# A sandwich layer on eight cores: the time-step product of blocks 3 to 7 as seven half-size products a pair of output tiles

### Which function is being tuned?

```python
xz = layernorm(x) @ W_in.T
u, z = split(xz, 2)
u = silu(conv3(u) + conv_b)                 # depthwise, along the sequence
delta = softplus(u @ W_dt.T)                # the time-step product
dA = exp(delta @ (-exp(A_proj)).T)
dBu = (delta @ B_proj.T) * u
xs[t] = dA[t] * xs[t-1] + dBu[t];  d[t] = d[t-1] + u[t] * xs[t]
y = (xs @ C_proj) * z * d
x = x + layernorm(y @ W_out.T)
out = x + layernorm(layernorm(x) @ W[idx] + b[idx])
```

### Which lines change?

In blocks 3 to 7 the 16 output tiles of the time-step product are taken as eight pairs. A pair (256 outputs, 2048 inputs, 512 columns) is a two-by-two product of halves (of outputs, of inputs, of the two sequences), and Strassen's form computes it with seven half-size products and sums of operands and results. `forms` makes the sums of weights once in the first phase, in 16 further ring slots stored to `s_f`; `u_forms` makes the sums of inputs on GpSimd into `act[1]`; `q_copy` and `q_add` join the products. A phase of these blocks loads 28 tiles for the product instead of 16. The fourth quarter of the output projection moves to the end of the u stage, and the fourth feed-forward quarter to the end of the time-step stage. The diff, cut:

```diff
+def phase_tiles(ph):
+    out = []
+    for tag, j in plain_tiles():
+        if ph >= 2 and tag == "D":
+            continue
+        if ph >= 2 and (tag, j) == ("A", 0):
+            out += [("Q", e) for e in range(28)]
+        out.append((tag, j))
+        if ph == 0 and tag == "D" and j % 2 == 1:
+            out += [("S", j - 1), ("S", j)]
+    return out
+OLD = {x: i for i, x in enumerate(plain_tiles())}
+TILES = [(ph, tag, j) for ph in range(NPH) for tag, j in phase_tiles(ph)]
+NTILES = len(TILES)
+N = {x: n for n, x in enumerate(TILES)}
...
+def q_bank(p, i):
+    return {1: (2, 7)[p % 2], 2: 3, 6: 3, 3: 4, 4: 4, 5: 5, 7: 5}[i]
+Q_ORDER = (1, 2, 3, 6, 5, 7, 4)
+Q_HALF = {1: 0, 6: 0, 2: 1, 3: 0, 4: 1, 5: 0, 7: 1}
...
+            def q_product(it, p, i):
+                u, x = q_pair(it, p), 7 * q_pair(it, p)
+                if i == 1:
+                    if p == 0:
+                        e.wait_ge(v_conv, 32 * it + 32)
+                    else:
+                        e.wait_ge(a_s1, u - 1)
+                elif p > 0 and i in (2, 3, 5):
+                    e.wait_ge(v_q, 4 * (u - 1) + {2: 1, 3: 3, 5: 4}[i])
+                d, k = p // 2, {1: 0, 2: 0, 3: 1, 6: 1, 5: 2, 7: 2, 4: 3}[i]
+                n = N[it - 1, "Q", 7 * d + (k if p % 2 == 0 or k == 3 else 4 + k)]
+                if i in (1, 3, 5) or (i == 4 and p % 2 == 0):
+                    wait_weights(e, n)
+                half = {1: 0, 2: 1, 3: 0, 6: 1, 5: 0, 7: 1, 4: p % 2}[i]
+                w = wslot(n)[:, half * HT:(half + 1) * HT]
+                dst = bank(q_bank(p, i))[:, Q_HALF[i] * T:(Q_HALF[i] + 1) * T]
+                src, o = {1: (ud[it], 0), 2: (ud[it], 2 * T), 3: (ud[it], 3 * T),
+                          5: (act[1], 0), 7: (act[1], T),
+                          6: (act[1], 2 * T), 4: (act[1], 3 * T)}[i]
+                for k in range(8):
+                    if p == 0 and i < 4:
+                        e.wait_ge(a_u, 16 * it + 2 * k + (1 if i == 1 else 2))
+                    elif p == 0 and i == 6:
+                        e.wait_ge(g_t, 8 * (it - 3) + k + 1)
+                    c = e.matmul(dst, w[:, k * 128:(k + 1) * 128],
+                                 src[:, k * 2 * NW + o:k * 2 * NW + o + T],
+                                 start=(k == 0), stop=(k == 7))
+                c.then_inc(pe_q, 1)
...
                         u_unit(2, m)
                 else:
                     for m in range(16):
-                        if m % 4 == 0:
+                        if m in (0, 4, 8):
                             wo_tile(it - 1, m // 4)
                         u_unit(it, m)
-                for m in range(16):
+                    wo_tile(it - 1, 3)
+                for m in range(16 if ph < 2 else 0):
                     if ph == 1:
                         if m in (2, 4):
...
-                        ff_tile(it - 1, m // 3 - 1)
+                            dt_unit(b, m, n)
+                for p in range(8 if ph >= 2 else 0):
+                    if p in (2, 3, 4):
+                        ff_tile(it - 1, p - 2)
+                    if p in (1, 2, 3, 5):
+                        h_tile(it - 1, (1, 2, 3, 5).index(p))
+                    for i in Q_ORDER:
+                        q_product(it, p, i)
+                if ph >= 2:
+                    ff_tile(it - 1, 3)
                 for m in range(16):
-                    n = n0 + 24 + 2 * m
+                    n = N[ph, "A", m]
                     if ph == 1:
                         if m in (1, 3, 5, 7):
...
+            def forms(p):
+                a, b = (wslot(N[0, "D", 2 * p + i]) for i in (0, 1))
+                c, d = (wslot(N[0, "S", 2 * p + i]) for i in (0, 1))
+                for x in (("D", 2 * p), ("D", 2 * p + 1)):
+                    wait_weights(e, N[0, x[0], x[1]])
+                for i in (0, 1):
+                    wait_free(e, N[0, "S", 2 * p + i])
+                s1, s3, s2, s4 = d[:, 0:HT], d[:, HT:2048], c[:, HT:2048], c[:, 0:HT]
+                e.tensor_tensor(s1, b[:, 0:HT], b[:, HT:2048], op=ALU.add).then_inc(v_form, 1)
+                e.tensor_tensor(s3, a[:, 0:HT], b[:, 0:HT],
+                                op=ALU.subtract).then_inc(v_form, 1)
+                e.wait_ge(v_form, 4 * p + 1)
+                e.tensor_tensor(s2, s1, a[:, 0:HT], op=ALU.subtract).then_inc(v_form, 1)
+                e.wait_ge(v_form, 4 * p + 3)
+                e.tensor_tensor(s4, a[:, HT:2048], s2, op=ALU.subtract).then_inc(v_form, 1)
+            def q_add(it, p, i):
+                u = q_pair(it, p)
+                f, uv = q_sums(p), q_uv(p)
+                e.wait_ge(pe_q, 7 * u + (4, 6, 7, 6)[i - 1])
+                if i == 1:
+                    e.wait_ge(a_s1, u + 1)
+                    if p >= 2:
+                        e.wait_ge(a_ln, u - 1)
+                    elif p == 0:
+                        e.wait_ge(a_u, 16 * it + 16)
+                    e.tensor_tensor(f[:, 0:2 * T], bank(q_bank(p, 2)), twice(q_s1(p)),
+                                    op=ALU.add).then_inc(v_q, 1)
+                elif i == 2:
+                    e.wait_ge(v_q, 4 * u + 1)
+                    e.tensor_tensor(uv, bank(q_bank(p, 5)), twice(f[:, 0:T]),
+                                    op=ALU.add).then_inc(v_q, 1)
+                elif i == 3:
+                    e.wait_ge(v_q, 4 * u + 2)
+                    e.tensor_tensor(f[:, 2 * T:4 * T], bank(q_bank(p, 3)), uv,
+                                    op=ALU.add).then_inc(v_q, 1)
+                else:
+                    e.tensor_tensor(f[:, 4 * T:5 * T], bank(q_bank(p, 5))[:, 0:T], uv[:, T:2 * T],
+                                    op=ALU.add).then_inc(v_q, 1)
...
+                    for m in range(12, 16):
+                        taps(it, m)
                     if ph == NPH - 1:
                         bias_parts()
-                    for g in range(4):
-                        ff_stats(it - 1, g)
-                        o_sum(it - 1, g)
+                    wo_stats(it - 1, 3)
+                    h_sum(it - 1, 3)
+                    for p in range(8):
+                        if p in (2, 3, 4):
+                            ff_stats(it - 1, p - 2)
+                        q_add(it, p, 1)
+                        if p == 0:
+                            h_stats(it - 1, 3)
+                        q_add(it, p, 2)
+                        q_add(it, p, 3)
+                        q_add(it, p, 4)
+                        if p in (2, 3, 4):
+                            o_sum(it - 1, p - 2)
+                    ff_stats(it - 1, 3)
                 for m in range(16):
...
+            def q_copy(it, p):
+                u = q_pair(it, p)
+                e.wait_ge(pe_q, 7 * u + 1)
+                if p >= 2:
+                    e.wait_ge(v_q, 4 * (u - 2) + 1)
+                elif p == 0:
+                    e.wait_ge(a_u, 16 * it + 16)
+                e.activation(q_s1(p), bank(q_bank(p, 1))[:, 0:T],
+                             AF.Identity).then_inc(a_s1, 1)
+            def q_softplus(it, p):
+                u = q_pair(it, p)
+                f = q_sums(p)[:, T:5 * T]
+                e.wait_ge(v_q, 4 * u + 4)
+                e.activation(f, f, AF.Exp).then_inc(a_ex, 1)
+                e.wait_ge(a_ex, u + 1)
+                e.activation(dl[it][:, 2 * p * NW:(2 * p + 2) * NW], f, AF.Ln,
+                             bias=1.0).then_inc(a_ln, 1)
...
+                for p in range(9 if ph >= 2 else 0):
+                    if p in (1, 2, 3, 5):
+                        h_turned(it - 1, (1, 2, 3, 5).index(p))
+                    if p < 8:
+                        q_copy(it, p)
+                    if p > 0:
+                        q_softplus(it, p - 1)
+                    if p in (1, 3):
+                        h_norm(it - 1, 2 + p // 3)
+                    if p in (3, 4, 5):
+                        ff_norm(it - 1, p - 3)
+                if ph >= 2:
+                    ff_norm(it - 1, 3)
                 for m in range(16):
...
+            def u_forms(it, j):
+                g = 8 * (it - 3) + j
+                x = ud[it][:, 2 * j * NW:(2 * j + 2) * NW].rearrange("p (s t) -> p s t", s=4)
+                t = act[1][:, 2 * j * NW:(2 * j + 2) * NW]
+                e.wait_ge(a_u, 16 * it + 2 * j + 2)
+                e.tensor_tensor(t[:, 0:2 * T].rearrange("p (s t) -> p s t", s=2),
+                                x[:, 1:4:2, :], x[:, 0:2, :],
+                                op=ALU.subtract).then_inc(g_q, 1)
+                e.wait_ge(g_q, 2 * g + 1)
+                e.tensor_tensor(t[:, 2 * T:3 * T], t[:, T:2 * T], x[:, 0, :],
+                                op=ALU.add).then_inc(g_q, 1)
+                e.wait_ge(g_q, 2 * g + 2)
+                e.tensor_tensor(t[:, 3 * T:4 * T], x[:, 2, :], t[:, 2 * T:3 * T],
+                                op=ALU.subtract).then_inc(g_t, 1)
...
-                    norm(2, c + 1)
-                    norm(3, c + 1)
```

(154 more changed lines are left out.)

149 lines of the change are left out of this document (62 added, 87 removed).

### What does the profiler show before the change?

One profiled execution on the slowest core, in us unless ns is written; L12 is line 12 of the kernel. 1 busy time (PEld: TensorE's weight loads), 2 busy tenths in 40 slices (PEclk: granted clock), 3 DMA queues, 4 the chain that ended last, 5 costly groups with the idle time before them and its releaser, 6 DMA issues.

```text
span 2614.4 us, 37482 instructions; the slowest of 8 cores (2610.3 to 2614.4 us)
## 1 busy us (share of the span) xinstructions
PE 2582.5 (99%) x13168; PEld 1272.3 (49%) x13168; DVE 1288.8 (49%) x1962; ACT 578.5 (22%) x838; POOL 356.5 (14%) x756
## 2 busy tenths in 40 slices
PE   7999999999999999999999999999999999999998
PEld 5544444446444455444554445544455444554443
DVE  6305564326347544375444745447453564545624
ACT  6542210004321014300142002420024100241002
POOL 2101111102112101120011200012001120001102
PEclk9999999999999999999999999999999999999999
DMA  8987759953435743557435573355733557244440
GB/s 203 219 221 186 194 142 196 199 128 87 156 135 177 199 142 103 183 169 208 134 101 183 167 223 108 121 177 164 231 103 116 185 153 236 95 130 161 152 154 33
DMA packets 119817, 416.69 MB, mean 159 GB/s; under 512 B 16340, under 2 KB 16340, under 8 KB 117588
## 3 DMA queue, kind: packets, MB, share of 16 engines
q1 hardware_dynamic: 106820, 373.93, 44.6%
q0 software_dynamic: 12816, 40.38, 10.5%
HBM read 395.35 MB, written 58.74 MB: 174 GB/s over the span
## 4 chain that ended last, share of the span: by engine, by line
PE 96%; DMA 1%; DVE 1%; ACT 1%; issue 1%; POOL 0%; SPq 0%; DVEq 0%; ACTq 0%; POOLq 0%
PE ps L589 17%; PE ps L629 17%; PE ps L603 17%; PE ps L616 16%; PE ps L642 9%; PE ps L443 9%; PE ps L554 7%; PE ps L489 4%; DMA wr<-s_w 1%; PE ps L472 1%; PE ps L509 1%; DMA act<-x 0%; DVE xs L819 0%; ACT xs L1235 0%; DVE xs L822 0%
## 5 line engine op out<-in xcount | busy, mean ns | idle before, releaser
L589 PE MATMUL ps<-act,wr 128*128 128x512 bf16 x2048 | 451.1, 379 | 0.0
L629 PE MATMUL ps<-act,wr 128*128 128x512 bf16 x1792 | 399.0, 379 | 0.0
L603 PE MATMUL ps<-act,wr 128*128 128x512 bf16 x1536 | 347.2, 379 | 0.5 <-DMA wr<-s_w 0.5
L616 PE MATMUL ps<-act,wr 128*128 128x512 bf16 x1536 | 347.2, 379 | 0.0
L589 PEld LDWEIGHTS ps<-act,wr 128*128 128x128 bf16 x2048 | 199.5, 98 | 235.2 <-issue 0.5
L968 DVE TENSOR_TENSOR db<-ps,act 128x512 f32<-128x512 f32 x128 | 88.4, 691 | 389.2 <-PE ps L616 389.2
L629 PEld LDWEIGHTS ps<-act,wr 128*128 128x128 bf16 x1792 | 175.0, 98 | 211.5
L616 PEld LDWEIGHTS ps<-act,wr 128*128 128x128 bf16 x1536 | 150.3, 98 | 181.2
L603 PEld LDWEIGHTS ps<-act,wr 128*128 128x128 bf16 x1536 | 150.0, 98 | 181.0 <-issue 1.0
L642 PE MATMUL ps<-xnT,wr 128*128 128x512 bf16 x1024 | 233.9, 380 | 0.0
L554 PE MATMUL ps<-xnT,wr 128*128 128x258 bf16 x2000 | 229.9, 273 | 3.5 <-DVE xs L822 3.0
(11 more groups left out here) (126 smaller groups left out, 2202.1 us busy)
## 6 DMA issues: line engine op xcount, KB each, us to landing
wr<-s_w SPq DMA_DIRECT2D x480, 512.0 KB, 3.4
s_w<-wr SPq DMA_DIRECT2D x80, 512.0 KB, 7.7
wr<-wst POOLq DMA_DIRECT2D x64, 512.0 KB, 9.5
h<-x SPq DMA_DIRECT2D x32, 512.0 KB, 5.0
o<-h SPq DMA_DIRECT2D x31, 512.0 KB, 4.9
h<-wst SPq DMA_DIRECT2D x11, 1024.0 KB, 6.4
x<-x SPq DMA_DIRECT2D x22, 512.0 KB, 5.7
x<-xt SPq DMA_DIRECT2D x40, 256.0 KB, 5.8
```

Of the source, the lines that this page charges most:

```text
L589: i = e.matmul(bank(dt_bank(it, m)), wt(n, k), mt(ud[it], k), start=(k == 0), stop=(k == 15))
L603: i = e.matmul(bank(A_BANK[j % 3]), wt(n, k), mt(dl[it], k), start=(k == 0), stop=(k == 15))
L616: i = e.matmul(bank(B_BANK[j % 3]), wt(n, k), mt(dl[it], k), start=(k == 0), stop=(k == 15))
L629: i = e.matmul(bank(A_BANK[c_ring(it, m)]), wt(n, k), mt(xh[it], k), start=(k == 0), stop=(k == 15))
```

### What were the times without the change?

| | |
|---|---|
| time, median of 3 (lowest, highest) | 2615.65 us (2614.35, 2618.23) |
| span of the profiled execution, slowest core (all cores) | 2614.4 us (2610.3 to 2614.4) |
| mean granted TensorE clock, median of die 0 and die 1 | 0.999, 0.999 |
| busy: TensorE, VectorE, ScalarE, GpSimd | 2582.5, 1288.8, 578.5, 356.5 us |
| chain that ended last: TensorE's share | 96% |
| time-step stage of block 4 (1010 to 1081 us): DMA share, rate | 0.48, 149 GB/s |
| TensorE's longest waits in the whole span | 11.4 us on the first layer norms, 3.0 us on the convolution |

### Did it help?

Slower: a run takes 2.9% more time than it did.

The changed kernel took 2693.4 us (median of 4, 2690.2 to 2695.0) against 2615.7 us (median of 3, 2614.4 to 2618.2): the ratio is 1.029, with a 95% interval of 1.028 to 1.031. It is 78 us slower, outside the range of 2598 to 2650. All times here are medians of the fast executions: now and then one takes some per cent longer, whatever the kernel (of the kernel before a fourth one, 2684.4 us), and these are left out.

A forecast was written before the change was run, and what follows sets the result against it. The prediction took TensorE to bound the kernel where the change acts. From 2616 us it took 31 saved on products, added 37 of waits and 3 for sum tiles: 2625 us, range 2598 to 2650.

The forecast's parts named there:

- the direction: Whole kernel: slower, with a chance of 0.60, against 0.27 for faster and 0.13 for the same.
- The price of the products: Time-step product: 448 matmuls of 256 columns take 48.3 to 50.0 us a block instead of 55.2, saving 6.2.
- The chain in the time-step stage: After pair 3 starts, the third feed-forward quarter waits about 3 us; with later pairs, 7.4 us a block, 37 over five.
- pair 5 by nearly 3: Time-step stage, one pair later: the same chain, 10.0 us against 7.4 for pair 5's second product, costs nearly 3 more.
- a remainder of 1.5: Time-step stage, pairs 5 and 6: what remains of the later chain costs about 1.5 us a block.
- its own sums of rows: Time-step stage: step times added from profile rows, 8.9 us against 6.1, then 10.0 against 7.4, then about 1.5.
- The sum: Whole kernel: 2616 us before, less 31 on products, plus 37 of waits and 3 for sum tiles, gives 2625.
- everything else hides behind TensorE: Where the change acts: TensorE's rows follow without a gap, 216 ns per 512-column matmul, 112 ns per 258-column one.
- pure cover: Stage changes: the moved fourth projection and feed-forward quarters save nothing, as TensorE didn't wait there, but cover the new sums' latency.
- 3 us to forming and storing 16 sum tiles: First stage: forming and storing 16 sum tiles of weights costs some 3 us in all.

### Why the prediction had the direction and missed the size

**The main cause.** The change is slower because its new work was put into the lists of GpSimd, VectorE and ScalarE ahead of small steps that TensorE waits for. With GpSimd's list reordered in the u stage alone the kernel took 2662 us, with VectorE's output sums put one pair later alone 2649, with both 2621, against 2693 with neither and 2616 before: order alone is 73 of the 78 us. As the product itself saves 31 us, some 109 us were lost in all; of the rest, 17 us went when the sum tiles of weights were left out as well.

**The price of the products was right.** The prediction took 108 to 112 ns for a matmul of 256 columns and a saving of 6.2 us a block. The trace has 109.3 ns, 49.0 us instead of 55.2, a saving of 6.2 us; with the output sums put later the time-step stage of blocks 3 to 6 took 64.6 to 64.9 us (core 6) where 70.9 stood before. In the Trainium skill, "TensorE: Matmul & The Clock Gate", section "Back-to-back issue gap", the warm gap of an isolated matmul is N/2.4 + 2.5 ns, which makes an estimate of 109.2 ns for 256 columns; the trace agrees with it, in a stream of matmuls (109.3).

**The chain in the time-step stage was right, and its cost too small.** The prediction followed the order of the lists: the third feed-forward quarter waits behind copy, softplus, layer norm, activations and output sum, by about 3 us, pair 5 by nearly 3, pairs 5 and 6 by a remainder of 1.5. The trace of block 3 has 2.65 us, then 2.58 + 0.66, then 0.46 + 0.66: 7.0 us of waiting against 7.4 forecast (its own sums of rows, 2.8, 2.6 and 1.5, make 6.9). Over the five blocks the waits are 35 us. But what the chain cost is 53 us, not 37: five blocks at 75.2 us are 376 us, and five times the 64.6 us that TensorE has to do are 323. The sum had no term for what runs behind a wait: the feed-forward's matmuls were busy 109.4 us instead of 101.3 and the products' 259.0 instead of 250.3 (with the output sums put later), 17 us more for the same work. After the 2.65 us wait the granted clock was a mixture of 1.2 and 2.4 GHz in each of the five blocks (0.66 to 0.69 over the next 5 us), so that 16 feed-forward matmuls took 5.15 to 5.30 us instead of 3.62; after the 2.58 us wait it was so in blocks 5 to 7 and stayed at 1.00 in blocks 3 and 4. And in the last block 7.4 us of bias steps, which stand ahead of the fourth h sum on VectorE, come with waits of 0.74 and 2.02 us. The direction owes this chain its sign, as 53 us outweigh the 31 saved; most of the 78 us came from what the sum left out.

**The step that failed: the sum had no term for the u stage.** The prediction said that everything else hides behind TensorE, priced VectorE's and ScalarE's order in the time-step stage, and took the moved projection quarter as pure cover. GpSimd's new input sums, in the u stage, weren't followed through its list at all. There they stand ahead of the layer-norm constants and wait for a silu that comes only after the next projection quarter; VectorE idles 2.94 us for those constants twice a block, TensorE 1.78 + 3.29 + 0.56 us in block 3, and the u stage grew from 56.2 to 63.7 us, 37 us over five blocks (27 of waits, and 9 more on the u units' matmuls, 238.9 us busy instead of 229.9). Reordering GpSimd's list alone brought it to 57.9 us and the time down by 31 us. In the Trainium skill, "PSUM — Partial Sum Buffer", section "Engine vs sequencer instructions", the queues of ScalarE, VectorE and GpSimd are called strict FIFO; the trace agrees, with constants at 993.20 us whose statistics were there at 988.67. The 1.6 us that stay are short waits for VectorE's convolution, where eight u units now stand in a row. Yet moving the fourth projection quarter to the stage change is no loss: with it put back, on top of both reorderings, the products waited there (4.99 + 1.79 us in block 3), and the time rose from 2621 to about 2666 us.

**The first phase was mis-sized.** The prediction gave 3 us to forming and storing 16 sum tiles, with no row for it. The profile has 16 us at the end of the phase (12 on the profiled core once block 2's first stage is past, which there had been 4 us longer before than on most cores), and with both reorderings the kernel took 2604 us instead of 2621 when it left these sums and their tiles out. Half the ring's eight slots were sum tiles, the transfers' share fell to 0.10 for 16 us, and then they ran full for 105 us with TensorE waiting 8.3 us, in two waits, for weight tiles. That the slots are the reason is read from the trace; it is not shown apart, as the experiment took slots, sums and stores away together.

Put together: 2625 forecast, plus 37 for the u stage, 16 for the time-step stage, 9 for the first phase and 4 for waits on weight tiles in block 6, makes 2691; 2693 was measured. Why block 6's A and B products wait (111.2 us on the profiled core before, 114.8 after, 116 to 120 with GpSimd's or both lists reordered) stays open.

### What carries over to other kernels?

When work moves to an idle engine, follow that engine's list, not its load: GpSimd was busy for 17% of the span, and still cost 37 us, because a small step that others wait for stood behind a large one that waits. Put each step that TensorE's next operand depends on ahead of all that nobody needs yet, in every list; moving three calls by one place gave back 44 us. And count ring slots, not only bytes: a tile that was formed on the chip here held its slot from the moment it was reserved.

### What did the runs show of the hardware?

Some short waits cost more than their length. In the changed kernel TensorE's granted clock was 0.66 over the 5 us behind the waits of 3.3 us (blocks 3 to 6), 0.50, which is the lower level throughout, over the 5 us behind 3.58 us (block 7), and 0.66 to 0.69 over the 5 us behind those of 2.65 us (all five blocks). Over the 5 to 9 us behind those of 2.58 us it was 1.00 in two blocks and 0.69 to 0.81 in three, and over the 7 us behind those of 1.78 us it was 1.00 in all five. With the projection quarter put back it was 0.72 over the 4.86 us behind a wait of 4.99 us. In the whole span, the u units' busy time rose from 229.9 to 238.9 us for the same work, and the feed-forward's was 109.4 us where it is 101.3 us with the output sums put later: 17 us in these two, most of it slow clock.

GpSimd's two-input sum of 512 bfloat16 columns took 1154 ns, and VectorE's operations in that stage kept their length (convolution taps 742 and 750 ns, 740 and 750 before). So the u stage's loss is not contention between the two engines.

Stores of weights around the first phase's time-step stage landed in a median of 16.0 us with the sum tiles, 11.0 without them and 9.4 before.
